# Projection and heads of each attention as one stage, with the first heads loaded ahead of the last four groups' stores

## What was changed

Each projection and its heads become one stage, so that the barrier between them goes; waits on single semaphores stand in its place. SyncE issues the loads of the first heads (six in attention 0, four in attention 1) after TensorE's last projection and ahead of the stores of the last four groups. Before the first head of each batch it waits for the stores of that batch only. In attention 1 the wait for all stores at the end of the projection moves to ScalarE's first turned probability. Some buffers of the heads' stages change places, so that the early work doesn't overwrite what the projection still reads.

```diff
@@ qkv0_sync
             for n in range(NG2):
                 b, kind = divmod(n, 2)
+                if n == NG2 - 4:
+                    sp.wait_ge(S["ab_ps"], NG2)
+                    sp.wait_ge(S["v_ps"], NBATCH)
+                    attn0_loads(sp, S, 0, EARLY0)
                 sp.wait_ge(S["lo"], n + 1)
...
@@ Attn0
+        EARLY0 = Attn0.NQ
+
         def attn0_sync(sp, S):
+            attn0_loads(sp, S, EARLY0, NH0)
+
+        def attn0_loads(sp, S, first, end):
             A = Attn0
-            for n in range(NH0):
+            for n in range(first, end):
                 b, h = divmod(n, H0)
                 at = n % A.NQ
-                if n == (NBATCH - 2) * H0:
-                    for i in range(4):
-                        sp.wait_ge(common[f"qk0_st{i}"], 64 * NG2 // 4)
-                    for i in range(2):
-                        sp.wait_ge(common[f"v0_st{i}"], 64 * NBATCH // 2)
+                if h == 0:
+                    for m in (2 * b, 2 * b + 1):
+                        sp.wait_ge(common[f"qk0_st{m % 4}"], 64 * (m // 4 + 1))
+                    sp.wait_ge(common[f"v0_st{b % 2}"], 64 * (b // 2 + 1))
...
@@ attn0_gpsimd
+            pool.wait_ge(S["v_ps"], NBATCH)
@@ attn0_scalar
+                if e == 2 * TT * D // SEQ:
+                    act.wait_ge(S["lo"], NG2)
@@ attn0_tensor
-            pe.wait_ge(S["ones"], 2)
+            pe.wait_ge(S["xT_lo"], KD * NBATCH)
             for g in range(NG0 + TAIL0):
+                if g == LS0:
+                    pe.wait_ge(S["ones"], 2)
+                    pe.wait_ge(S["by_sin"], NG2 - 1)
+                if g == LA0:
+                    pe.wait_ge(S["by_sin"], NG2)
+                    pe.wait_ge(S["v_lo"], 2 * NBATCH)
@@ qkv1_sync
+                if n == NG - 4:
+                    sp.wait_ge(S["ab_ps"], NG)
+                    sp.wait_ge(S["v_ps"], NBATCH)
+                    attn1_loads(sp, S, 0, EARLY1)
                 sp.wait_ge(S["lo"], n + 1)
...
-            for i in range(4):
-                sp.wait_ge(S[f"st{i}"], 16 * NG // 4)
-            for i in range(2):
-                sp.wait_ge(S[f"vst{i}"], 16 * NBATCH // 2)
-
@@ Attn1
+        EARLY1 = 4
+
         def attn1_sync(sp, S):
+            attn1_loads(sp, S, EARLY1, NH1)
+
+        def attn1_loads(sp, S, first, end):
             A = Attn1
+
+            def stored(b):
+                for i in range(4):
+                    sp.wait_ge(S[f"st{i}"], 16 * len(range(i, NGRP1 * (b + 1), 4)))
+                sp.wait_ge(S[f"vst{b % 2}"], 16 * (b // 2 + 1))
...
-            load_q(0)
-            load_kv(0)
-            for n in range(1, NH1):
+            for n in range(first, end):
+                if n % H1 == 0:
+                    stored(n // H1)
                 load_q(n)
                 if n % 4 == 0:
                     load_kv(n // 4)
@@ attn1_scalar
+                    if e == QT1:
+                        act.wait_ge(S["lo"], NG)
...
+                if t == 0:
+                    for slot in range(4):
+                        act.wait_ge(S[f"st{slot}"], 16 * NG // 4)
@@ attn1_tensor
+                if g == 0:
+                    pe.wait_ge(S["by_sin"], NG - 2)
+                if t == 0:
+                    pe.wait_ge(S["summed"], sums_before(NG - 2))
+                if a == 0:
+                    pe.wait_ge(S["by_sin"], NG)
+                    pe.wait_ge(S["v_lo"], 2 * NBATCH)
@@ stages
+        stage_e = joined(qkv1, attn1)
+        stage_b = joined(qkv0, attn0)
-        for name, stage in (("ffn_a", routed), ("qkv_b", qkv0), ("attn_b", attn0), ("ffn_c", routed_again), ("ffn_d", fp4),
-                            ("qkv_e", qkv1), ("attn_e", attn1), ("ffn_f", fp4_final)):
+        for name, stage in (("ffn_a", routed), ("attn_b", stage_b), ("ffn_c", routed_again), ("ffn_d", fp4),
+                            ("attn_e", stage_e), ("ffn_f", fp4_final)):
```

More of the change, by code:

```diff
@@ L1164, in macaron @@
             prob = F.take(NP, SEQ)
+            F.at = Qkv0.F.at - 3 * 2 * SEQ
+            o_all = F.take(2, QT0, D)
+            F.at = Qkv0.F.at
             o_sb = F.take(2, SEQ)
-            o_all = F.take(2, QT0, D)
             neg_max = F.take(3, QT0)
@@ L2181, in macaron @@
             pT_hi, pT_lo = R.take(2, SEQ), R.take(2, SEQ)
+            prob = F.take(3, QT1, SEQ)
+            F.at = Qkv1.F.at
             row_sum, r_sum, neg_max = F.take(3 * QT1), F.take(3 * QT1), F.take(3 * QT1)
-            prob = F.take(3, QT1, SEQ)
             s_ps, pT_ps, o_ps = psum[:, 0:2, :], psum[:, 2:4, :], psum[:, 4:6, :]
@@ L2376, in _, with behind, both, joined @@
                 pool.wait_ge(common["consts"], 4)
+        def behind(first, second):
+            def both(engine, S):
+                first(engine, S)
+                second(engine, S)
+            return both
+        def joined(one, two):
+            return (one[0] + " " + two[0],) + tuple(behind(a, b) for a, b in zip(one[1:], two[1:]))
         def run_stage(name, names, sync, gpsimd, scalar, vector, tensor):
```

## The computation

```python
x = x + 0.5 * _L0_ffn_ref(_layernorm(x), ...)
x = x + _L0_attn_ref(_layernorm(x), W1, W2, W3, Wo)
x = x + 0.5 * _L0_ffn_ref(_layernorm(x), ...)
x = x + 0.5 * _L1_ffn_ref(_layernorm(x), ...)
x = x + _L1_attn_ref(_layernorm(x), Wq, Wk, Wv, Wo)
x = x + 0.5 * _L1_ffn_ref(_layernorm(x), ...)

# attention 0: 8 heads of 32, rotary q and k, scores / sqrt(8)
q, k, v = (einsum('bse,pe->bsp', emb, W).reshape(B, H, S, D) for W in (W1, W2, W3))
attn = softmax(einsum('bhqd,bhkd->bhqk', rope(q), rope(k)) / sqrt(8))
out = _row_linear(swap(einsum('bhqk,bhkd->bhqd', attn, v)), Wo)
# attention 1: 16 query heads of 64 over 4 key heads, rotary q and k
attn = softmax(einsum('bqkgd,bskd->bkgqs', qg, k) * DH ** -0.5)
out = einsum('bkgqs,bskd->bqkgd', attn, v).reshape(B, L, H * DH) @ Wo
```

## Where the time went without the edit

| | |
|---|---|
| time, median of 3 runs | 3102.02 us (3095.48 to 3104.09) |
| the profiled execution | 3104.77 us, span 3102.6 us |
| TensorE matmul busy | 2782.5 us, 90% |
| VectorE, ScalarE, GpSimd busy | 2182.2, 1795.9, 1575.9 us |
| granted TensorE clock, mean | 0.956 |
| attention 0: store issues of the last groups end, first load of a head issued | 608.8, 610.0 us |
| attention 1: last store issued, first load of a head issued | 1923.8, 1931.6 us |
| attention 1: first head's turned probabilities written by ScalarE | 1952.5 us |
| DMA busy in 1910 to 1920 us, GB/s | 100%, 380 |

### Its profile

One profiled execution on the slowest core, in us unless ns is written; L12 is line 12 of the kernel. 1 busy time (PEld: TensorE's weight loads), 2 busy tenths in 40 slices (PEclk: granted clock), 3 DMA queues, 4 the chain that ended last, 5 costly groups with the idle time before them and its releaser, 6 DMA issues. The chain is left out here.

```text
span 3102.6 us, 48969 instructions
## 1 busy us (share of the span) xinstructions
PE 2782.5 (90%) x16752; PEld 2339.7 (75%) x16752; DVE 2182.2 (70%) x4076; ACT 1795.9 (58%) x3497; POOL 1575.9 (51%) x1444
## 2 busy tenths in 40 slices
PE   7999987399997999997999786999999999996998
PEld 6899876256664888886889565777777777776888
DVE  6533446288885754446887696888888888886886
ACT  3444444177774444543555443788888888884554
POOL 3201147489996421123322497676666766662332
PEclk9999999699998999998999898999999999998999
DMA  5357524644442135742000487322222222201000
GB/s 185 136 206 274 198 77 147 198 111 96 96 94 70 61 150 175 266 153 83 1 0 1 137 294 292 101 69 72 67 67 72 72 72 65 70 25 56 14 20 21
DMA packets 277281, 338.47 MB, mean 109 GB/s; under 512 B 157830, under 2 KB 204166, under 8 KB 270150
## 3 DMA queue, kind: packets, MB, share of 16 engines
q1 hardware_dynamic: 261451, 234.66, 24.8%
q0 software_dynamic: 11520, 95.24, 8.3%
q10 hardware_dynamic: 4091, 5.77, 0.5%
HBM read 219.83 MB, written 115.74 MB: 108 GB/s over the span
## 5 line engine op out<-in xcount | busy, mean ns | idle before, releaser
L152 PE MATMUL psum<-rounded 128*128 128x512 f32 (+3 forms) x1728 | 628.4, 364 | 96.6 <-DVE x L1700 32.7
L2239 POOL TENSOR_TENSOR plain<-plain 128x512 f32<-128x512 f32 x512 | 516.7, 1041 | 248.4 <-DVE plain L2292 248.4
L153 PE MATMUL psum<-rounded 128*128 128x512 f32 (+3 forms) x1728 | 609.5, 353 | 0.0
L154 PE MATMUL psum<-rounded 128*128 128x512 f32 (+3 forms) x1728 | 607.9, 352 | 0.0
L2255 ACT ACTIVATE plain<-psum,plain 128x512 f32<-128x512 f32 x512 | 353.8, 691 | 165.1 <-DVE plain L2282 164.8
L2282 DVE TENSOR_REDUCE plain<-psum 128x1 f32<-128x512 f32 x512 | 351.6, 687 | 137.9 <-PE psum L2333 125.4
L152 PEld LDWEIGHTS psum<-rounded 128*128 128x128 f32 (+1 forms) x1728 | 339.3, 196 | 137.7 <-issue 69.0
L645 DVE TENSOR_TENSOR rounded<-plain,rounded 128x512 fp32r<-128x512 f32 x272 | 194.2, 715 | 350.6 <-ACT rounded L452 345.2
L162 POOL TENSOR_TENSOR plain<-plain 128x256 f32<-128x256 f32 (+2 forms) x131 | 158.6, 1226 | 423.7 <-DVE plain L1632 377.2
L154 PEld LDWEIGHTS psum<-rounded 128*128 128x128 f32 (+1 forms) x1728 | 338.5, 196 | 34.6
L153 PEld LDWEIGHTS psum<-rounded 128*128 128x128 f32 (+1 forms) x1728 | 339.7, 197 | 22.7
(11 more groups left out here) (216 smaller groups left out, 5975.4 us busy)
## 6 DMA issues: line engine op xcount, KB each, us to landing
rounded<-qk_d SPq DMA_DIRECT2D x640, 64.0 KB, 2.0
qk_d<-rounded SPq DMA_DIRECT2D x40, 1024.0 KB, 4.7
rounded<-qk_d SPq DMA_DIRECT2D x256, 128.0 KB, 2.7
qk_d<-rounded SPq DMA_DIRECT2D x64, 256.0 KB
y_sorted<-plain SPq DMA_DIRECT2D x19, 512.0 KB, 4.4
plain<-x_sorted SPq DMA_DIRECT2D x18, 512.0 KB, 12.1
v_d<-rounded SPq DMA_DIRECT2D x32, 256.0 KB, 5.3
rounded<-v_d SPq DMA_DIRECT2D x64, 128.0 KB, 2.5
```

The source lines that it names most:

```text
L152: nc.tensor.matmul(out_, w_hi, v_hi, start=start, stop=False)
L153: nc.tensor.matmul(out_, w_hi, v_lo, start=False, stop=False)
L154: return nc.tensor.matmul(out_, w_lo, v_hi, start=False, stop=stop)
L2239: nc.gpsimd.tensor_tensor(pr, pr, A.r_sum[:, at:at + 1].to_broadcast([P, SEQ]), ALU.mult).then_inc(S["norm"], 1)
```

## A guess before measuring

At both boundaries nothing computes: all wait for SyncE's queue of stores and loads. From 3102 us, 3 (first attention) and 15 (second) come off: 3084 us, 3075 to 3094 us with 8 chances in 10.

## On the chip

Change in run time: -0.53%.

| | before | after |
|---|---|---|
| time, median | 3101.99 us (3095.48 to 3104.09, 5 runs) | 3084.41 us (3082.80 to 3085.09, 5 runs) |
| ratio after to before | | 0.9947, 95% interval 0.9933 to 0.9962 |
| the profiled execution, its span | 3104.77, 3102.6 us | 3082.80, 3081.1 us |
| TensorE matmul busy | 2782.5 us | 2783.2 us |

The account below looks back on a forecast made before the run.

Parts of the forecast that it names:

- Attention 1 gains 15 us: Second attention's start: scores start near 1921 instead of 1937.6, 16.5 us earlier, less 1.5 us for delayed stores; gain 15 us.
- the early loads would land behind stores already queued: Second attention: SyncE issues loads at about 1913, landing behind some 2 MB of earlier stores; scores start near 1921.
- The fear that the delayed stores would hold up ScalarE's first turned probability: Second attention: stores of groups 36 to 39 slip about 5 us, landing near 1936, when needed; 1.5 us taken off.
- Attention 0 gains 6 us, less 3 for the half clock: First attention's start: seventh head's loads land near 632 instead of 638.5, 6 us gained, about 3 lost at half clock.
- the seventh head's loads still stand behind the last stores: First attention: six heads' loads, then 31.6 us of stores, delay the seventh's to 627.7; TensorE waits some 15 us.
- 26 score matmuls: First attention before the change: count read from windows 614.5 to 640, placing the seventh head (the 25th) near 638.5.
- The half clock: First attention: TensorE restarts at half clock after waiting for the seventh head, losing about 3 of the 6 us gained.

## Afterwards

### Why the prediction was right, and where two of its steps missed

The main cause of the measured 17.6 us is attention 1's boundary. Before, SyncE issued the first head's loads only after all stores of the projection had landed, and TensorE's first score came 24.9 us after its last projection matmul. With the loads of four heads ahead of the last four groups' stores this is 9.1 us, and the heads of attention 1 end 15.4 us sooner counted from the end of their projection. With attention 1 alone changed, the kernel took 0.9950 (0.9933 to 0.9966) of the time before, 15.8 us less.

**"Attention 1 gains 15 us": right, size and mechanism.** The prediction put the first score about 8 us after the last projection matmul; it came 9.1 us after. It said that the early loads would land behind stores already queued. From the first load's issue to the first score it took 8.8 us, where it had taken 6.0 us before, with all stores landed (1931.60 to 1937.62); 1.7 of these 2.8 us are the issuing of the first four loads. With the stages joined but all loads right behind the last stores, the first load was issued 5.4 us sooner after the projection than before, but the first score came only 1.2 us sooner, after a wait of 23.4 us. So it is the place in the queue that counts, and not the barrier or the wait for all stores. The Trainium skill ("DMA: Bandwidth & Descriptors", Queues, rings and completion order) says that each DMA engine consumes the descriptors of one queue in ring order; those traces agree, as the loads took 10.3 us from issue to first score right behind the last stores and 6.0 us with none ahead of them. The fear that the delayed stores would hold up ScalarE's first turned probability was worth 1.5 us in the sum; the wait was 0.7 us.

**"Attention 0 gains 6 us, less 3 for the half clock": mechanism right, both terms mis-sized.** The prediction said that the seventh head's loads still stand behind the last stores, so that most of an earlier start comes back as one wait before that head. That is what happened: TensorE starts 31 us sooner after its projection, SyncE issues stores for 30.3 us ahead of the seventh head's loads, and TensorE waits 23.5 us for them, where the prediction had said 15. The 24 score matmuls ahead of it ran faster than assumed, 578.4 to about 605 us, which gains nothing, as they end in that wait. Counted from the last projection matmul, the seventh head's first score came after 68.3 us before and after 61.0 us with the change, 7.3 us sooner where 6 were forecast. The 6 rested on a misread count: it took 26 score matmuls from three windows up to 640 us (8, 10 and 8) and so put the seventh head near 638.5. One window over the same stretch has 24, as a matmul that runs across an edge is counted in both windows, and the 25th started at 641.2. The half clock (1.2 of 2.4 GHz) then took back 2.2 us, not 3: from that score to the transpose of the sixth head's shift it was 4.0 us before and 6.2 after. The prediction let it last some 14 us; after the wait of 23.5 us the granted clock was 0.56 in 628 to 636 us and 1.00 from 636 on (before, near 0.50 from 610 until about 628). What is left is 5.1 us at that transpose and 5.0 us at the end of the heads. Over all traces the heads took 410.3, 411.2 and 414.4 us as before (mean 412.0) and 405.3, 403.7 and 403.4 us with six early heads (mean 404.1): 7.9 us, against 3 forecast. With three early heads instead of six the transpose came 70.1 us after the projection, 2.9 us later than with six; the kernel took 3091.5 us, but that difference in time is not clear of noise.

**A step that the prediction lacked: about 5 us are given back in the feed-forward behind attention 0.** There VectorE waits for the load of the second 4-bit weight matrix: 6.7 us before, 11.8 us after, and TensorE waits behind it, 4.3 us before and 10.9 us after. The stage takes 452.2 us instead of 447.3. With attention 0 alone changed, its heads ended 6.6 us sooner, the feed-forward took 4.9 us longer, and the time of the kernel was that of before (ratio 0.9999, 0.9990 to 1.0009). With the first matrix handled and that load issued five steps earlier, the stage took 439.6 us in the kernel before and 439.2 in the changed one; the kernel before gained 5.4 us, the changed one 15.1 us, and the two then differed by 27.6 us instead of 17.6. That the change lost time at this wait is shown; its full size isn't, since 2 us of the 15.1 show in no single stage.

**Why the sum was right.** Forecast: 3 + 15 = 18 us. By the means of the traces: 7.9 + 16.0 (893.1 us for the heads of attention 1 as before, 877.1 changed) - 4.9 = 19 us. By the two traces of before and change alone: 5.0 + 15.4 - 4.9 = 15.5 us. Timed: 17.6. The 15 us of attention 1 were foreseen; that the total came within half a microsecond is partly luck. Two errors cancelled: too little for attention 0 (by 2 to 5 us) and nothing for the feed-forward (5 us).

**What stays open.** The 4-bit load took 12.7 us from issue to first use before (1183.71 to 1196.42) and 19.6 us after (1172.39 to 1192.01). At that time ScalarE's stores of other weights, GpSimd's two indirect weight loads and SyncE's activations share the DMA engines. Together they moved bytes as fast in both, 302 and 314 GB/s, but GpSimd's queue moved more while the load was under way, though in part only because that lasted longer (its packets, MB and share of the 16 engines' time, in 1183.7 to 1196.4 us before, then in 1172.4 to 1192.0 us after):

```profile
q0 software_dynamic: 175, 2.64, 59.1%
```

```profile
q0 software_dynamic: 281, 4.23, 58.0%
```

The Trainium skill ("DMA: Bandwidth & Descriptors", Queues, rings and completion order) says that a DMA engine goes round among its queues, a packet at a time. That a load in one queue takes longer when others have more queued would fit it; no run here varied that. The wait was long (11.8 to 12.1 us) with the change, with attention 0 alone changed, and with both stages joined without early loads, and in these GpSimd's queue moved 4.2 MB meanwhile; it was short (5.7 to 6.7 us) before, with attention 1 alone changed, and with three early heads, with 2.6 MB. So a shorter attention 0 doesn't settle it, nor does the joined stage; what does was not found. Each kernel has one trace, so it isn't known either whether the wait differs between executions of one kernel.

### What to carry to other kernels

Where one engine issues the stores of one stage and the loads of the next, look at what stands in its queue ahead of the first load of the next stage: moving that load ahead of the stores paid 15.8 us here, and removing only the barrier and the wait for all stores paid nothing in the time. Ask also what the first load that still stands behind the stores will wait for: 31 us at the first score became 5 us at the seventh head. When counts are read from neighbouring windows, look at one window over the whole stretch as well: 26 score matmuls were 24. Compare traces stage by stage, also in stages that the change doesn't touch: a load that is only just late there (a wait of 6.7 us) gave back 4.9 us, and moving it and its matrix five steps earlier was worth 15.1 us in the changed kernel, 13.0 of which its trace shows in that stage.

### What the runs showed of the hardware

- The first four loads of attention 1 took SyncE 3.47 us to issue with stores of 1 MB under way (4.78 us right behind the last stores, with no early loads), against 1.75 us when the stores had landed:

```profile
1931.60 1.75 SPq L2200 DMA_DIRECT2D rounded<-qk_d  x4
```

- After an idle time TensorE's return to full clock took no fixed time. In attention 0 before it was about 14 us after 41.1 us of idling (first score 614.5, full clock near 628, TensorE busy 47% and 91% of the windows 610 to 620 and 620 to 630). In the changed kernel it was about 19 us after 10.1 us (first score 578.4, granted clock 0.50 up to 595 and full near 597.5, busy 54% and 96% of the windows 575 to 585 and 585 to 595), which ended in the wait for the seventh head and cost nothing, and about 7 us after that wait of 23.5 us (busy 88% of 628 to 636).
- One and the same load of 704 KB took 12.7 us in one kernel and 19.6 us in another, in a stage whose code is the same in both, while all DMA queues together moved 302 and 314 GB/s.
